# The order of the bias and projection products of a batch on TensorE

### What is the reference?

```python
e = jnp.stack([tbl_0[ids[:, 0]], ..., tbl_25[ids[:, 25]]], axis=1)   # 512 x 26 x 64
x = layer_norm(dense_t @ Wd.T, gd, bd)
y = layer_norm(jnp.einsum('bnd,ed->bne', sparse_t, Ws), gs, bs)
y = jnp.einsum('bne,pn->bep', y, Wsi)
y = layer_norm(y, gsi, bsi)
y = jnp.swapaxes(y, 1, 2)
T = jnp.concatenate([x[:, None, :], y], axis=1)
Z = jnp.einsum('bnd,bmd->bnm', T, T)
out = layer_norm(Z[:, TRIL_I, TRIL_J] @ Wl.T, gl, bl)
...
h = jnp.concatenate([z, r_dense_t], axis=1)
h = jnp.maximum(h @ W_top1 + b_top1, 0.0)
h = jnp.maximum(h @ W_top2 + b_top2, 0.0)
y = h @ W_top3
```

### What was edited?

Bias and projection half by half.

Before, both bias products were issued, then both projections. After, the bias of the first half is followed by its projection, then come the bias and the projection of the second half. The products themselves, their operands and the semaphores are the same.

```diff
                 for h in range(HALF):
-                    few = slice(D * h, D * h + BIAS_ROWS)
+                    few, half = slice(D * h, D * h + BIAS_ROWS), slice(D * h, D * h + D)
                     nc.tensor.matmul(ps_p[:, h, :].rearrange("p (s q) -> p s q", q=PR), bs_parts[few, :],
                                      sc_parts[few, :].rearrange("p (s q) -> p s q", s=1).broadcast_to(
                                          [BIAS_ROWS, SPB, PR]), start=True, stop=True, skip_group_check=True)
-                for h in range(HALF):
-                    half = slice(D * h, D * h + D)
                     mm = nc.tensor.matmul(ps_p[:, h, :], ws_g[half, :], mix[half, s % 2, :],
                                           start=False, stop=True, skip_group_check=True)
                 mm.then_inc(bank_projected, 1)
```

### Where does the old version spend its time?

How to read it: one execution, slowest core, us unless ns; L and a number is a source line. 1 busy time by engine, 2 the same in 40 slices (tenths; PEclk the granted TensorE clock), 3 DMA queues, 4 the chain that set the end, 5 groups by cost and what they waited for, 6 DMA issues and landing times.

```text
span 186.6 us, 4525 instructions
## 1 busy us (share of the span) xinstructions
PE 157.5 (84%) x1809; PEld 102.4 (55%) x1809; DVE 112.0 (60%) x227; ACT 83.2 (45%) x178; POOL 101.0 (54%) x108
## 2 busy tenths in 40 slices
PE   0096997989796969999998899999977989869984
PEld 0085563564465555567785463779546454654463
DVE  1698915724887682667787845896788484410310
ACT  3002074246965550456469243657575615511312
POOL 2777777777777777777777777777700000000000
PEclk9999999999999655899999969999999699999999
DMA  5713543333432122111111311101111000020000
GB/s 184 266 21 82 127 111 69 87 86 90 110 84 58 24 62 67 25 28 23 29 32 28 87 37 28 32 21 33 31 40 40 0 0 4 4 70 0 0 0 0
DMA packets 6623, 9.91 MB, mean 53 GB/s; under 512 B 2659, under 2 KB 3379, under 8 KB 6502
## 3 DMA queue, kind: packets, MB, share of 16 engines
q1 hardware_dynamic: 3226, 6.16, 11.5%
q0 software_dynamic: 3328, 3.41, 8.6%
q10 hardware_dynamic: 50, 0.06, 0.2%
HBM read 8.32 MB, written 0.00 MB: 45 GB/s over the span
## 4 chain that ended last, share of the span: by engine, by line
POOL 40%; PE 28%; issue 15%; DVE 7%; ACT 5%; DMA 2%; ACTq 1%; DVEq 0%
POOL emb L367 40%; PE ps_m L1103 5%; PE ps_j L1112 3%; PE ps_m L1127 3%; PE ps_p L1058 3%; PE ps_j L1040 2%; PE ps_z L1073 2%; PE ps_t L1103 2%; PE ps_m L1135 2%; ACTq L435 1%; DVE p_var L776 1%; DMA emb<-in_tables,row_index 1%; ACT sq_p L418 1%; DMA rows_sb<-in_rows_at 1%; PE ps_u L1027 1%
## 5 line engine op out<-in xcount | busy, mean ns | idle before, releaser
L367 POOL DMA_INDIRECT emb<-in_tables,row_index x104 | 100.8, 969 | 34.3 <-issue 31.4
L776 DVE TENSOR_REDUCE p_var<-sq_p 128x32 f32<-128x1024 f32 x16 | 19.5, 1220 | 19.6 <-ACT sq_p L418 19.4
L1040 PE MATMUL ps_j<-wsi_c,rows_n 128*128 128x192 f32 (+4 forms) x128 | 23.4, 330 | 3.2 <-DVE rows_n L767 3.2
L1040 PEld LDWEIGHTS ps_j<-wsi_c,rows_n 128*128 128x128 f32 x128 | 21.1, 207 | 6.8 <-DVE rows_n L767 5.7
L426 ACT ACTIVATE z_rows<-ps_z,consts_sb 32x264 f32<-32x264 f32 x48 | 22.6, 471 | 1.4 <-PE ps_z L1073 1.0
L793 DVE TENSOR_TENSOR items<-ps_p,p_rstd 128x512 f32<-128x512 f32 x32 | 20.6, 686 | 0.6
L1058 PE MATMUL ps_p<-mix,ws_g 64*128 64x512 f32 x64 | 20.7, 728 | 0.0
L418 ACT ACTIVATE sq_p<-ps_p 128x1024 f32<-128x1024 f32 x16 | 16.4, 1026 | 8.0 <-PE ps_p L1058 7.5
L1027 PE MATMUL ps_u<-gram,emb_t 64*128 64x64 f32 x208 | 16.5, 298 | 2.3 <-ACT emb_t L399 2.2
L1027 PEld LDWEIGHTS ps_u<-gram,emb_t 64*128 64x128 f32 x208 | 14.4, 205 | 5.6 <-ACT emb_t L399 3.0
L1073 PEld LDWEIGHTS ps_z<-items 128*32 128x32 f32 x1024 | 12.5, 121 | 8.6 <-issue 7.2
(11 more groups left out here) (102 smaller groups left out, 177.9 us busy)
## 6 DMA issues: line engine op xcount, KB each, us to landing
emb<-in_tables,row_index POOLq DMA_INDIRECT x104, 2.4
w_sb<-in_w SPq DMA_DIRECT2D x3, 256.0 KB
consts_sb<-in_consts SPq DMA_DIRECT2D x1, 663.0 KB, 4.1
dense_wd<-in_dense SPq DMA_DIRECT2D x1, 640.0 KB, 5.3
w_sb<-in_w SPq DMA_DIRECT2D x1, 512.0 KB, 6.2
w_sb<-in_w SPq DMA_DIRECT2D x4, 128.0 KB
wl_sb<-in_wl_slots SPq DMA_DIRECT2D x1, 320.0 KB
z_qp<-z_rows SPq DMA_DIRECT2D x4, 80.0 KB
```

Of the source, the lines that this page charges most:

```text
L367: pool.indirect_dma_start(out=emb[:, i, c, h, :], out_offset=None, in_=tables, in_offset=bass.IndirectOffsetOnAxis(ap=row_index[:, at:at + ...
L776: nc.vector.tensor_reduce(p_var[:, s % 2, :].rearrange("p (h s) -> p h s", h=HALF), sq_p[:].rearrange("p h (s q) -> p h s q", q=PR), AX.X, ...
L1040: mm = nc.tensor.matmul(out[:, o0:o0 + nb, :], rows_n[:, i % 2, c].rearrange("p h d -> p (h d)"), wsi_c[:, SPC * c + b0:SPC * c + b0 + nb, :],
```

### How fast was the old version?

| what | value |
|---|---|
| time before, median of 3 runs | 188.49 us (186.54 to 189.37) |
| the profiled execution: own time, span | 188.38 us, 186.6 us |
| granted TensorE clock, mean of the span | 0.945 |
| TensorE matmul busy | 157.5 us (84%) |
| TensorE weight load busy | 102.4 us (55%) |
| VectorE busy | 112.0 us (60%) |
| ScalarE busy | 83.2 us (45%) |
| GpSimd busy | 101.0 us (54%) |
| chain that ended last | GpSimd 40%, TensorE 28%, issue 15%, VectorE 7%, ScalarE 5% |

### Did it help?

The kernel now needs 15.9% more time.

The changed kernel took 218.06 us (median of 4 runs, 214.81 to 220.08), the kernel before 187.51 us in the same series: a ratio of 1.159, with a 95% interval of 1.137 to 1.180. Some executions of one program run a few per cent slower than the others at a lower granted clock, and every ratio here leaves them out, so it can differ from the quotient of the medians. The profiled execution took 214.81 us, its span grew from 186.6 to 213.0 us, and the mean granted clock of TensorE fell from 0.945 to 0.888.

The account below looks back on a forecast made before the run. The prediction took the chain through GpSimd's gather to bound the kernel until 101.86 us, then partly TensorE's projections: 2 to 4 us from nine batches plus 7 and 1 us from seven, about +11 us, giving 199 us, range 190.5 to 206 us.

Parts of the forecast that it names:

- the two halves would run one behind the other: TensorE's four product groups per batch: run in sequence, each half costing 0.32 + 1.13 us, a batch going from 1.45 to 2.90 us.
- most of the first nine batches' loss would vanish in slack: Nine batches before the gather at 101.86 us: their 13 us partly lost to slack behind GpSimd, 2 to 4 us remaining.
- the last seven batches would cost 8 us: Batches after the gather: four on the chain, 2 x 1.45 + 2 x 2 = 7 us, the other three about 1 us.
- the other three: Three of the last seven batches, lying partly beside VectorE and ScalarE: about 1 us together.
- The 2 us that the prediction took for a batch at half clock: Two of the four later batches on the chain, at half clock: 2 us added for each.
- The clock, which the prediction left as it was: TensorE's granted clock: no change forecast; two of the four later chain batches counted at full and two at half clock.
- The way to the other side: Second half's bias beside first half's projection: one 0.32 us step added per batch, 191 us; chance 0.23 for within 2%.

### Why was the prediction right in direction and far too small in size?

The prediction was 199 us, with a range up to 206 us; 218.06 us were measured.

- **That the two halves would run one behind the other: right.** The prediction took a batch's bias and projection products from 1.45 to 2.90 us at full clock; they went to 2.80 us, so 1.35 us more for each of 16 batches, 21.6 us in all. This lost overlap is the main cause of the slower kernel. What takes the overlap away is the height of the products. In the changed order a 9-row bias and a 64-row projection alternate, and at each border TensorE neither starts the next product nor loads its weights until the last 0.08 us of the one in front. With the bias rows filled up with zeros to 64, in the same changed order, both halves ran side by side again, a batch took 1.24 us and the kernel 186.49 us against 187.88 us. So neither the order of the halves nor the change between bf16 and f32 does it alone: the order costs time only where it puts products of 9 and of 64 rows in turn. The Trainium skill, page "TensorEngine Tiling (Array Packing)", section "Key Properties", states that changing the tiling mode drains TensorE and that different tiles can load and multiply in parallel. The trace agrees, if a product of 9 rows and one of 64 count as two modes: one such change inside a batch went with 1.45 us, three with 2.80 us, none with 1.23 to 1.24 us.

- **That most of the first nine batches' loss would vanish in slack: wrong, and this is the step that failed.** The prediction saw the chain of waits run through GpSimd's gather until 101.86 us and left 2 to 4 us of their 13 us. With only these nine batches half by half the kernel took 203.9 us against 187.88 us, 14 to 16 us more. In the kernel with the whole change the tenth batch's bias began at 118.3 us instead of 106.1 us, 12.2 us later. That is the size of 9 x 1.35 us, but it is a balance: from the first batch's bias on TensorE was busy 14.3 us longer, 13.1 us of it in bias and projection products, and idle 2.1 us less. The chain names the wait that ended last; it doesn't say that TensorE has room. TensorE's own idle rows do:

```profile
PE ps_j L1040 <- DVE rows_n L767: 3.2, 5, 1.7
PE ps_t L1014 <- DMA emb<-in_tables,row_index: 3.1, 3, 1.2
```

  These are waits of TensorE in the kernel before (total us, times, longest us). It had waited for gathered rows 3.1 us in the whole span, 1.8 us of it between the first and the tenth batch's bias. In the changed kernel no such wait is left there: 1.8 us is all that the gather could give back. TensorE's other idle time there waits for VectorE and ScalarE, which work on TensorE's products, so most of it moves along: of 8.8 us between the two batches 6.7 us were still there.

- **That the last seven batches would cost 8 us: too little.** The prediction counted four of them in full, 7 us, as the chain of waits passes the projections of four, and 1 us for the other three, which it took to lie beside VectorE and ScalarE. With only the seven changed the kernel took 205.55 us, 17.7 us more. In the kernel with the whole change the stretch from the tenth batch's bias on grew by 14.2 us: TensorE was busy 15.3 us longer in it, 11.4 us of that in bias and projection products, and idle 1.1 us less, so nearly all of the seven batches' loss lay on the path, not that of four batches. The 2 us that the prediction took for a batch at half clock came from two batches that ran at it only in part; they lost 1.9 and 1.5 us (from 2.10 to 3.98 us and from 2.20 to 3.71 us), so this term was near, and the three others and the clock were what it had too low.

- **The clock, which the prediction left as it was.** The mean granted clock fell from 0.945 to 0.888. With the two levels of 2.4 and 1.2 GHz that is 2 x 0.055 x 186.6 = 20 us of the span at the lower level before and 2 x 0.112 x 213.0 = 48 us after. The bias and projection products alone, before and after (stretch, length, TensorE's busy time in them and records, granted clock, DMA share, GB/s):

```profile
0.00:186.60 186.60, 26.05 (x96) 0.95 0.21 53
```

```profile
0.00:213.00 213.00, 50.58 (x96) 0.89 0.18 47
```

  They grew by 24.5 us: 21.6 us is the lost overlap at full clock, and 2.9 us came on top in batches at the lower level. The one batch that ran wholly at it in both kernels went from 2.62 to 5.14 us, so there the overlap itself is worth 2.5 us. TensorE's other products, which did not change, grew by 28.6 - 24.5 = 4.1 us at the lower clock; the large products with `wl_sb` alone went from 14.1 to 17.6 us, from 615 to 746 ns each. TensorE's idle time fell by 2.2 us. 21.6 + 2.9 + 4.1 - 2.2 = 26.4 us is the growth of the span. So the main cause, the lost overlap, makes at least 21.6 us of it, some four fifths. The lower clock makes 4.1 us in unchanged products, and with the lost overlap a share of the 2.9 us.

- **The way to the other side, that the second bias would run beside the first projection for 191 us:** it did not happen with 9-row biases. With 64-row biases the chip did better than that, and no step was added at all.

The lower clock came with the lost overlap in every execution: where all or some batches ran half by half with 9-row biases, the mean granted clock was 0.850 to 0.914 in all 12 executions, and in the 39 of the kernel before and of the two with 64-row biases it was 0.927 to 0.981. How the one lowers the other stays open. With only the last seven batches changed, the clock of the profiled execution was already lower ahead of the first changed batch, 0.91 against 0.94, and no run held the lost overlap and the clock apart.

### What carries over to other kernels?

Here products that share TensorE by rows, 9 and 64 of them, ran side by side only while their heights agreed; other heights were not tried. Keep products of one height together, or fill the short ones up with zeros, which cost nothing here (a bias of 64 rows streamed in the same 0.38 us as one of 9) and made the order of the four products indifferent. Before calling added work hidden because the chain of waits runs through another engine, look at the idle time of the engine that gets the work, and at who ends it: idle time that ends on the other engine (1.8 us here in the stretch concerned) is what can take work up, and most of the rest moves along. Busy time that doubles while the mean of one record and their number stay is lost overlap.

### What did the runs show of the hardware that was not expected?

With all four products 64 rows high, TensorE started the second half's bias beside the first half's, although the program put the first half's projection in between: the timeline has both bias records from 81.95 us and the projections from 82.17 us on. Weights are loaded ahead within the same rows too: the projection's load began 0.01 us after the bias started to stream, while with 9-row biases it began 0.31 us after.
